# One block instead of two, two early gathers, tail fills on two queues, a Silu table loaded ahead, and the second batch's projection moved up

## Chip, cores and metric

One core of a Trainium2 chip runs the whole kernel. The metric is the time of one execution on the device in microseconds (us); three executions of the kernel before gave 1020.77, 1025.39 and 1026.69, so the median is 1025.39.

## What is computed

A pre-norm transformer layer on 32 batches of 256 tokens of 128 features, in fp32: attention with 16 heads of 8 features, causal, with a bias per head, and then a mixture of experts with 8 experts, of which each token takes two.

```python
x = x + attn(layernorm(x), W_Q, W_K, W_V, W_O)        # 16 heads, causal, linear bias
h = rmsnorm(layernorm(x)) * ln_w
vals, idx = top_k(h @ Wg + bg, 2); w = softmax(vals)
for e in range(8):                                     # F = 512
    y_e = (silu(h @ W1a[e] + b1a[e]) * (h @ W1b[e] + b1b[e])) @ W2[e] + b2[e]
    out += w_e * y_e                                   # w_e is 0 where e was not chosen
x = x + out
```

## The kernel before, in words

The work has two parts, each a block of its own (L323 and L1199): a function for each of the five engines, and where a block ends all engines wait for each other before the next begins.

**Part A** does attention and routing. Its loop (`schedule`, L274) runs over i from -3 to 35, each i with two halves h = 0 and 1, and every engine runs its own `iteration(i, h, even)` in that order: the waits on semaphores alone tie them together. It is a pipeline over batches. Iteration i computes the scores for the row maxima of batch i+1 (`for_max`), the scores for the exponentials of batch i (`for_exp`), projects queries and keys of batch i+2 (`project`), normalises batch i+3 and finishes batch i-2. The scores need queries and keys in a layout that only a trip through DRAM gives. TensorE projects into the bank `X[1]` (L896, L897), ScalarE copies that to `hi` (L548), VectorE computes `lo` (`low_parts`, L607), the queue of SyncE writes both to the DRAM image `roles` (`write_roles`, L412 to L416), and reads them back as `km`, `qm` and `dense` with four transfers for each (`read_masked`, `read_dense`, L389 and L396). TensorE waits for `s1_placed` before the first maxima scores of a batch. In the order of SyncE, for i = -1: the reads of `qm` and `dense` for batch 0, then `write_roles(1)`, then (h = 1) the reads of `km` and `dense` for batch 1. On TensorE, `project` stands behind `for_max(0)`, `for_exp(0)` and `for_max(1)` of its iteration, on VectorE `low_parts` behind `maxima(g, 0)` and `maxima(g, 1)`.

Every second iteration routes two batches (512 tokens, 1024 rows) as one group: VectorE picks the experts and their places, and GpSimd scatters the rows to the DRAM array `expert_inputs` with eight indirect transfers (`send_rows`, L491). There are 16 groups, the last two of which are placed in iterations 33 and 35. The region of an expert starts at a fixed row, and its rows follow in the order in which they were placed. Behind the last group VectorE works out which expert each slot of part B serves (L850 to L887; `routed` counts at L883), and SyncE reads the eight ends of the regions from `tail_row` and fills 512 rows behind each with empty rows, DRAM to DRAM, 264 KB each (L455 to L459).

**Part B** runs the experts in slots of 512 rows (7 of them of 256). For a slot, SyncE gathers rows into `xg` (L1215), TensorE transposes them (L1395), ScalarE and VectorE split them into `xhl` (L1313, L1347), both also split the weights of the expert into `w1_now` (L1292, L1359), TensorE multiplies (L1385), ScalarE applies Silu (L1302), VectorE multiplies (L1333), TensorE applies W2 (L1406), and GpSimd adds the rows to the result (L1256). At its start SyncE waits for all tail fills, for the fill of the empty slots and for all scatters, gathers slots 0 and 1, and then loads `w2` and `b2`:

```python
first_tiles = tiles_of(0, 2)                     # L1216, two register loads
sp.wait_ge(tails_filled, 16 * E)
sp.wait_ge(empty_filled, 16)
sp.wait_ge(scattered, 16 * 2 * TILES)
load(0, 0, 4, first_tiles[0])
load(0, 1, 4, first_tiles[1])
```

Of the kernel before, what the change touches and what calls it, by code (L numbers as in the profile page):

```python
# [15 lines left out]
def build_program(nc, x_in, wq_in, wk_in, wv_in, wo_in, const_f32, const_bf16, const_dense, const_masked, ln_w_in, wg_in, bg_in, w1a_in, b1_in,  # L16
# [9 lines left out]
    P = 128  # L26
# [27 lines left out]
    with ctx:  # L54
# [42 lines left out]
        order_known = sem("order_known")  # L97
        routed = sem("routed")
# [6 lines left out]
        def wait(eng, semaphore, value):  # L105

            if not isinstance(value, int) or value > 0:
                eng.wait_ge(semaphore, value)

        with ExitStack() as part_a:  # L110
# [27 lines left out]
            pk0 = sba("pk0", [P, 2, 2, NG, S], fp32)  # L138
            pk1 = sba("pk1", [P, 2, 2, NG, P], fp32)
# [15 lines left out]
            dropped = sba("dropped", [1, SLOT_TILES + 3], fp32)  # L155
            expert_f = sba("expert_f", [1, SLOT_TILES + 3], fp32)
            tile_f = sba("tile_f", [1, 2, SLOT_TILES + 3], fp32)
            tail_row = sba("tail_row", [1, E], i32)
            last_slots = [sba(f"last_slots{i}", [P, 2, RT], u32) for i in range(2)]
# [5 lines left out]
            xrows = sba("xrows", [P, RT, 2, ROW], fp32)  # L165
# [12 lines left out]
            slot_now = sba("slot_now", [P, 2, RT], u32)  # L178
# [55 lines left out]
            nought = sba("nought", [P, 1], fp32)  # L234
# [55 lines left out]

            def within(n):

                return not isinstance(n, int) or 0 <= n < NB
# [29 lines left out]
            block = part_a.enter_context(nc.Block())  # L323

            @block.sync
            def _(sp):
# [91 lines left out]
                def iteration(i, h, even):  # L418
# [30 lines left out]
                    if isinstance(i, int):  # L449
# [5 lines left out]
                tails = nc.values_load_multi_w_load_instructions(tail_row[0:1, :], [sp.engine], min_val=0,  # L455
                                                                 max_val=E * REGION * CHUNK - CHUNK)[1]
                for e in range(E):
                    sp.dma_start(xs_dram[bass.ds(tails[e], CHUNK), :],
                                 empty_in[e * CHUNK:(e + 1) * CHUNK, :]).then_inc(tails_filled, 16)  # L459

            @block.gpsimd
            def _(pool):
# [21 lines left out]
                def send_rows(i, h):  # L484

                    rows, slots = rows_and_slots(i)
                    pool.wait_ge(slots_ready, i - 3)
                    pool.sem_inc(turn_p, 1)
                    for t in range(2 * h, 2 * h + 2):
                        for choice in range(2):  # L490
                            nc.gpsimd.indirect_dma_start(  # L491
                                xs_dram, bass.IndirectOffsetOnAxis(slots[:, choice, t:t + 1], 0),
                                rows[:, t, choice, :], None).then_inc(scattered, 16)
# [24 lines left out]
            def _(act):  # L518
# [60 lines left out]
                schedule(act, iteration)  # L579

            @block.vector
            def _(dve):
# [196 lines left out]
                def iteration(i, h, even):  # L779
# [10 lines left out]
                    if h == 1 and within(i - 1):  # L790
                        weighted_values(i, 0)
                    pick(0)
# [22 lines left out]
                    if h == 0 and within(i + 2):  # L815
                        low_parts(i + 2)
                    if h == 1 and sends_at(i, even):
                        places_of_rows(i)
# [22 lines left out]
                links = [0]  # L841
# [48 lines left out]
            def _(pe):  # L890
# [98 lines left out]
                def iteration(i, h, even):  # L989
# [22 lines left out]

                    for_max(0)
# [25 lines left out]
                    if h == 0 and within(i + 2):  # L1039

                        wait(pe, oT_ready, 2 * i)
                        if ends:
                            wait(pe, lo_ready, i + 2)
                        pe.wait_ge(xnT_ready, i + 3)
                        project(par)
# [59 lines left out]
        with ExitStack() as part_b:  # L1105
# [93 lines left out]
            block_b = part_b.enter_context(nc.Block())  # L1199

            @block_b.sync
            def _(sp):
# [5 lines left out]
                def load(k, s, n, tile=None):  # L1208
# [9 lines left out]
                sp.wait_ge(tails_filled, 16 * E)  # L1218
                sp.wait_ge(empty_filled, 16)
                sp.wait_ge(scattered, 16 * 2 * TILES)  # L1220
                load(0, 0, 4, first_tiles[0])
                load(0, 1, 4, first_tiles[1])
                sp.dma_start(w2[:, :], w2_in).then_inc(w2_loaded, 16)
                sp.dma_start(b2[:, :], b2_in.rearrange("(a e) d -> a (e d)", a=1)
                             .to_broadcast([P, E * D])).then_inc(w2_loaded, 16)

# [13 lines left out]
            @block_b.gpsimd  # L1240
            def _(pool):
# [18 lines left out]
                pool.wait_ge(x1_stored, 16 * NB)  # L1260
# [21 lines left out]
            @block_b.scalar  # L1282
# [35 lines left out]
            @block_b.vector  # L1318
# [54 lines left out]
            @block_b.tensor  # L1373
            def _(pe):
# [37 lines left out]
                slot_schedule(pe, iteration)  # L1412

# [94 lines left out]
```

## Time and profile before

| | us |
|---|---|
| median of three executions | 1025.39 (1020.77 to 1026.69) |
| the profiled execution | 1023.83 |
| its span, first to last instruction | 1021.7 |
| part A: first expert count final, `routed` | about 638 |
| part B: first matmul of an expert | 658.91 |

TensorE is busy for 909.6 us of the span, 89%. A stretch in which it waits is the place to look for time, and there are two long ones: at the start, up to 80 us, and between the parts, from 628 to 659 us. A line of the timeline gives start, length, engine, line of the kernel, operation, result and operand, and in brackets how long the engine had been idle before and what ended that. "SPq" is the queue of SyncE while it issues a transfer: its length is that of the issue, not of the transfer. In the chain of waits a line "DMA x<-y" runs from the issue to the landing.

### The profile page before, as it was taken

What the parts mean: (1) busy time and instruction counts of PE and PEld (TensorE: products, weight loads), DVE (VectorE), ACT (ScalarE), POOL (GpSimd) and SP (SyncE); (2) the same over time, 40 slices, a digit from 0 to 9 for tenths busy, and PEclk for the clock granted to TensorE, in tenths of its full rate; (3) what the DMA queues carried; (4) which work ended last, traced back from release to release, by engine and by line L of the source; (5) the groups of instructions that cost most, each with busy time, mean ns of one, the idle gap of its engine ahead of it and who ended that gap; (6) DMA issues with size and microseconds to landing.
All of it is one profiled execution on the core that took longest, in us unless ns stands there. A gap on an engine that the chain in (4) does not pass through costs nothing.

```text
span 1021.7 us, 25287 instructions
## 1 busy us (share of the span) xinstructions
PE 909.6 (89%) x7110; PEld 697.8 (68%) x7111; DVE 701.2 (69%) x2047; ACT 520.1 (51%) x1052; POOL 402.4 (39%) x358
## 2 busy tenths in 40 slices
PE   1689999999999999999889971299999999999985
PEld 1456667666666676666567641188888888888884
DVE  4656878888888888888777746166666666666653
ACT  2255555555555555555545530155555555555553
POOL 3000121342243124313402335127766766666664
PEclk8799999999999999999989985599999999999998
DMA  6656656555555555556746342624344344344330
GB/s 180 164 159 183 191 158 171 159 172 152 164 168 159 148 164 170 163 145 169 207 141 178 99 136 100 230 43 62 44 57 63 47 56 63 47 59 56 38 40 6
DMA packets 115193, 125.31 MB, mean 123 GB/s; under 512 B 16436, under 2 KB 85812, under 8 KB 114740
## 3 DMA queue, kind: packets, MB, share of 16 engines
q1 hardware_dynamic: 90600, 107.64, 37.5%
q0 software_dynamic: 24544, 17.07, 12.0%
q8 instruction: 25, 0.41, 0.2%
q14 instruction: 24, 0.20, 0.1%
HBM read 77.19 MB, written 51.80 MB: 126 GB/s over the span
## 4 chain that ended last, share of the span: by engine, by line
PE 71%; issue 7%; DMA 7%; DVE 7%; POOL 3%; SPq 2%; ACT 2%; DVEq 1%; POOLq 0%; ACTq 0%
PE ab_ps L1385 18%; PE sc L936 12%; PE y_psb L1406 11%; PE x L946 5%; PE sc L902 5%; PE sc L905 4%; POOL expert_inputs L491 3%; PE x L949 2%; DMA dense<-roles 2%; PE x L1100 2%; PE x L1062 2%; DMA out_dram<-ys,result_now 2%; PE xt_ps L1395 2%; DVE negmax L621 2%; PE x L966 1%
## 5 line engine op out<-in xcount | busy, mean ns | idle before, releaser
L1256 POOL DMA_INDIRECT out_dram<-ys,result_now x142 | 227.2, 1600 | 149.1 <-DMA out_dram<-ys,result_now 57.9
L621 DVE TENSOR_REDUCE negmax<-sc 128x2 f32<-128x512 f32 (+1 forms) x384 | 245.8, 682 | 50.9 <-PE sc L936 47.0
L528 ACT ACTIVATE pk<-sc 128x512 f32<-128x512 f32 x384 | 209.0, 599 | 65.8 <-PE sc L936 60.0
L1385 PE MATMUL ab_ps<-xhl,w_now 128*128 128x512 f32 (+1 forms) x936 | 221.1, 384 | 8.2 <-DVE hT L1333 5.2
L1385 PEld LDWEIGHTS ab_ps<-xhl,w_now 128*128 128x128 f32 x936 | 163.3, 192 | 38.9 <-DVE w_now L1359 7.6
L1333 DVE SCALAR_TENSOR_TENSOR hT<-ab_ps,bias_now,sa 128x512 f32<-128x512 f32 (+1 forms) x156 | 109.3, 701 | 103.8 <-ACT sa L1302 75.3
L1302 ACT ACTIVATE sa<-ab_ps,bias_now 128x512 f32<-128x512 f32 (+1 forms) x156 | 100.8, 646 | 138.8 <-PE ab_ps L1385 135.9
L936 PE MATMUL sc<-km,dense 128*128 128x512 f32 x384 | 145.6, 460 | 24.6 <-DMA dense<-roles 24.6
L466 POOL TENSOR_SCALAR var_eps<-mean_var 128x2 f32<-128x2 f32 x32 | 6.1, 191 | 354.5 <-DVE mean_var L592 354.5
L936 PE MATMUL sc<-qm,dense 128*128 128x512 f32 x384 | 144.1, 456 | 0.0
L1406 PEld LDWEIGHTS y_psb<-w,hT 128*128 128x128 f32 x1136 | 132.7, 192 | 3.9 <-issue 1.3
L1406 PE MATMUL y_psb<-w,hT 128*128 x1136 | 133.5, 275 | 1.1 <-DVE hT L1333 1.1
L491 POOL DMA_INDIRECT expert_inputs<-xrows,slot_now x112 | 108.9, 973 | 56.7 <-issue 29.9
L534 ACT COPY oT<-x 128x512 f32<-128x512 f32 x64 | 37.5, 585 | 141.6 <-PE x L949 129.4
L905 PE MATMUL sc<-cb 128*128 128x256 bf16 x512 | 100.0, 275 | 1.2 <-DVE negmax L621 1.2
L936 PEld LDWEIGHTS sc<-km,dense 128*128 128x128 f32 x384 | 63.6, 195 | 37.2 <-issue 21.0
L946 PE MATMUL x<-pk,va 128*32 128x256 f32 x1024 | 81.2, 389 | 0.1
L902 PE MATMUL sc<-cb 128*128 128x512 bf16 x256 | 77.8, 386 | 0.0
L936 PEld LDWEIGHTS sc<-qm,dense 128*128 128x128 f32 x384 | 63.5, 192 | 10.9 <-issue 0.3
L905 PEld LDWEIGHTS sc<-cb 128*128 128x128 bf16 x512 | 45.0, 98 | 22.0 <-issue 15.4
L1292 ACT ACTIVATE w_now<-w,ln_w 128x1024 fp32r x39 | 44.5, 1142 | 22.9 <-issue 22.9
L1359 DVE SCALAR_TENSOR_TENSOR w_now<-w,ln_w,w_now 128x1024 fp32r<-128x1024 f32 x39 | 50.3, 1290 | 5.1 <-ACT w_now L1292 4.9
(141 smaller groups left out, 1134.5 us busy)
## 6 DMA issues: line engine op xcount, KB each, us to landing
dense<-roles SPq DMA_DIRECT2D x256, 96.0 KB
roles<-hi SPq DMA_DIRECT2D x64, 256.0 KB
km<-roles SPq DMA_DIRECT2D x128, 96.0 KB
qm<-roles SPq DMA_DIRECT2D x128, 96.0 KB
xg<-expert_inputs SPq DMA_DIRECT2D x32, 264.0 KB, 3.0
roles<-lo SPq DMA_DIRECT2D x32, 256.0 KB
out_dram<-xs SPq DMA_DIRECT2D x32, 128.0 KB, 2.9
w<-in_dram SPq DMA_DIRECT2D x16, 256.0 KB
```

The source lines that it names most:

```text
L491: nc.gpsimd.indirect_dma_start(xs_dram, bass.IndirectOffsetOnAxis(slots[:, choice, t:t + 1], 0), rows[:, t, choice, :], None).then_inc(sca ...
L528: nc.scalar.activation(out.rearrange("p g q -> p (g q)"), bank2(u, b), ACT.Exp).then_inc(exp_ready, 1)
L621: reduce(dst, src, AX.X, ALU.max, negate=True).then_inc(max_ready, 1)
L902: nc.tensor.matmul(bank, ident_bf, pattern, start=True, stop=False, skip_group_check=True)
L905: nc.tensor.matmul(diag, ident_bf, pattern[:, 0:2 * P], start=True, stop=False, skip_group_check=True)
L936: nc.tensor.matmul(bank_of(u, b), dense[:, par, p, w, b if u == 0 else u - 1, block], moving, start=False, stop=True, skip_group_check=Tru ...
L946: nc.tensor.matmul(X[1][32 * head:32 * head + 32, c * S:(c + 1) * S], va[:, par, 0, first_head + head, :], pk0[:, p, c, head, :], start=Tr ...
L1256: nc.gpsimd.indirect_dma_start(out_rows, bass.IndirectOffsetOnAxis(result_now[:, o, t:t + 1], 0), ys[:, o, t, :], None, bounds_check=TILES ...
L1302: nc.scalar.activation(sa[:, c % 2, 0:n[1] * P], ab_ps[c % 2][0][:, 0:n[1] * P], ACT.Silu, bias=bias_now[:, s, c:c + 1]).then_inc(silu_rea ...
L1333: stt(hT[:, s, c, 0:w], ab_ps[c % 2][1][:, 0:w], bias_now[:, s, FC + c:FC + c + 1], sa[:, c % 2, 0:w], ALU.add, ALU.mult).then_inc(h_ready, 1)
L1385: last_i = nc.tensor.matmul(ab_ps[c % 2][ab][:, 0:n[1] * P], w1_now[:, s, wpart, ab, c * P:(c + 1) * P], xhl[:, s, xpart, 0:n[1] * P], sta ...
L1406: last_i = nc.tensor.matmul(y_psb[o][:, t * D:(t + 1) * D], hT[:, o, c, t * P:(t + 1) * P], w2[:, bass.ds(e[0] * F + c * D, D)], start=c = ...
```

## The change

It has four parts. (1) Both parts run in one block, and the buffers that are still being read at the end of part A (`pk0`, `pk1`, `xrows`, the slots, `tail_row` and a few more) get memory of their own. (2) The tail fills are split: SyncE does four, ScalarE the other four on its own DMA queue. The gathers of slots 0 and 1 no longer wait for everything: GpSimd raises `rows_sent` to 1 once the first 14 of the 16 groups have landed, and to 2 when all scatters and fills have. VectorE works out ahead of the 15th group's placement whether expert 0 already has over 512 and over 1024 rows, and SyncE waits for 1 or 2 accordingly. (3) ScalarE runs a Silu on one column behind its part A. (4) In iteration -1, `project` and `low_parts` of batch 1 stand in front of the first scores and the first maxima.

```diff
@@ fill_tails, called by SyncE and ScalarE
+            def fill_tails(eng, queue, first, n):
+                tails = nc.values_load_multi_w_load_instructions(tail_row[0:1, first:first + n], [eng.engine], min_val=0,
+                                                                 max_val=E * REGION * CHUNK - CHUNK)[1]
+                for m, e in enumerate(range(first, first + n)):
+                    queue.dma_start(xs_dram[bass.ds(tails[m], CHUNK), :],
+                                    empty_in[e * CHUNK:(e + 1) * CHUNK, :]).then_inc(tails_filled, 16)
@@ SyncE, end of part A
                 sp.wait_ge(routed, 1)
-                tails = ...
-                for e in range(E):
-                    sp.dma_start(...)
+                fill_tails(sp, nc.sync, 0, E // 2)
@@ GpSimd, send_rows
+                    if isinstance(i, int) and i == NB + 1 and h == 0:
+                        pool.wait_ge(scattered, 16 * 2 * RT * (NB // 2 - 2))
+                        pool.sem_inc(rows_sent, 1)
@@ ScalarE, end of part A
+                nc.scalar.activation(nought[:, :], nought[:, :], ACT.Silu)
+                act.wait_ge(routed, 1)
+                fill_tails(act, nc.scalar, E // 2, E // 2)
@@ VectorE, iteration
+                    ahead = isinstance(i, int) and i == -1
+                    if h == 0 and ahead:
+                        low_parts(i + 2)
                     pick(0)
                     if within(i + 1):
                         maxima(g, 0)
...
-                    if h == 0 and within(i + 2):
+                    if h == 0 and within(i + 2) and not ahead:
                         low_parts(i + 2)
+                    if isinstance(i, int) and h == 1 and i == NB + 1:
+                        ts_(counted[:, :], slot_positions[:, 1:3], float(CHUNK), float(CHUNK), ALU.mult, ALU.add).then_inc(tables_chain, 1)
+                        dve.wait_ge(tables_chain, 1)
+                        ts_(sent_needed[:, :], counted[:, :], next_rows[0:1, 0:1], 1.0, ALU.is_gt, ALU.add)
@@ TensorE, iteration
+                    def project_next():
+                        wait(pe, oT_ready, 2 * i)
+                        if ends:
+                            wait(pe, lo_ready, i + 2)
+                        pe.wait_ge(xnT_ready, i + 3)
+                        project(par)
+                    ahead = ends and i == -1
+                    if h == 0 and ahead:
+                        project_next()
                     for_max(0)
...
-                    if h == 0 and within(i + 2):
-                        ... project(par)
+                    if h == 0 and within(i + 2) and not ahead:
+                        project_next()
@@ SyncE, part B
-                sp.wait_ge(tails_filled, 16 * E)
-                sp.wait_ge(empty_filled, 16)
-                sp.wait_ge(scattered, 16 * 2 * TILES)
-                load(0, 0, 4, first_tiles[0])
-                load(0, 1, 4, first_tiles[1])
+                needed = nc.values_load_multi_w_load_instructions(sent_needed[0:1, 0:2], [sp.engine], min_val=1, max_val=2)[1]
+                for m in range(2):
+                    sp.wait_ge(rows_sent, needed[m])
+                    sp.sem_inc(turn_s, 1)
+                    load(0, m, 4, first_tiles[m])
                 ...
+                sp.wait_ge(rows_sent, 2)
@@ GpSimd, part B
+                pool.wait_ge(scattered, 16 * 2 * TILES)
+                pool.wait_ge(tails_filled, 16 * E)
+                pool.wait_ge(empty_filled, 16)
+                pool.sem_inc(rows_sent, 1)
                 pool.wait_ge(x1_stored, 16 * NB)
```

All `@block_b.` functions become `@block.` functions, and the block is closed at the end of the kernel.

## Rows read from the trace of the kernel before

**Rows 1.** Waits of TensorE over the whole run: us in total, times, longest

```profile
PE xt_ps L1395 <- DMA xg<-expert_inputs: 27.0, 1, 27.0
PE sc L936 <- DMA dense<-roles: 24.6, 5, 12.1
```

**Rows 2.** Chain of waits, the start: start, length, what

```profile
24.57 1.19 PE sc L936 x2
...
30.62 2.72 DMA roles<-lo
...
36.31 5.86 DMA dense<-roles
...
56.94 3.20 DMA dense<-roles
```

**Rows 3.** Timeline of SyncE's queue, the start

```profile
21.45 1.61 SPq L389 DMA_DIRECT2D dense<-roles  x4
29.61 0.38 SPq L412 DMA_DIRECT2D roles<-hi  x1
...
33.49 1.54 SPq L396 DMA_DIRECT2D km<-roles  x4
...
49.53 0.43 SPq L416 DMA_DIRECT2D roles<-lo  x1
54.11 1.55 SPq L396 DMA_DIRECT2D km<-roles  x4
```

**Rows 4.** Timeline of the other engines, the start

```profile
11.75 0.40 ACT L568 COPY xnT<-x 128x256 f32<-128x256 f32 x1
...
28.81 0.58 ACT L548 CAST hi<-x 128x512 fp32r<-128x512 f32 x1 [16.67 <-PE x L897]
...
33.77 2.45 DVE L621 TENSOR_REDUCE negmax<-sc 128x2 f32<-128x512 f32 x4
...
42.30 1.19 PE L936 MATMUL sc<-km,dense 128*128 128x512 f32 x2 [7.61 <-DMA dense<-roles]
```

**Rows 5.** Stretches of 2 us: engines' busy us, PEclk, DMA share, GB/s

```profile
26.00:28.00 2.00, 2.00 (x6) 1.63 (x6) 2.00 (x6) 0.00 (x0) 0.00 (x0) 0.50 0.76 210
28.00:30.00 2.00, 2.00 (x9) 1.13 (x8) 0.94 (x2) 0.58 (x1) 0.00 (x0) 0.64 0.08 29
...
50.00:52.00 2.00, 2.00 (x35) 1.10 (x34) 1.90 (x6) 0.64 (x2) 0.00 (x0) 1.00 0.89 299
```

**Rows 6.** Chain of waits, between the parts

```profile
638.04 0.76 SPq L455
...
646.20 5.15 DMA expert_inputs<-in_dram
...
651.91 3.04 DMA xg<-expert_inputs
```

**Rows 7.** Timeline of all engines, 608 to 665 us

```profile
608.63 0.95 POOL L491 DMA_INDIRECT expert_inputs<-xrows,slot_now  x1 [0.30 <-issue]
...
619.02 1.09 POOL L491 DMA_INDIRECT expert_inputs<-pk,last_slots  x1 [2.23 <-DVEq L755]
...
641.08 5.64 SPq L458 DMA_DIRECT2D expert_inputs<-in_dram  x8
...
649.22 1.15 ACT L1292 ACTIVATE w_now<-w,ln_w 128x1024 fp32r x1 [22.88 <-issue]
...
658.91 2.93 PE L1385 MATMUL ab_ps<-xhl,w_now 128*128 128x512 f32 x6 [2.81 <-DVE w_now L1359]
660.65 1.28 ACT L1302 ACT_TABLE_LOAD   x1 [3.92 <-PE ab_ps L1385]
...
664.02 0.69 ACT L1302 ACTIVATE sa<-ab_ps,bias_now 128x512 f32<-128x512 f32 x1 [0.69 <-PE ab_ps L1385]
```

**Rows 8.** Landing times of the tail fills, line 458

```profile
DMA to landing us min/median/max: 3.6/4.7/5.1
```

**Rows 9.** DMA issues from 490 to 520 us: the fill of the empty slots

```profile
expert_inputs<-in_dram SPq DMA_DIRECT2D x1, 1848.0 KB, 10.3
```

More of the change, by code:

```diff
@@ L97, in build_program @@
         order_known = sem("order_known")
+        rows_sent = sem("rows_sent")
+        counted = sb("counted", [1, 2], fp32)
+        sent_needed = sb("sent_needed", [1, 2], i32)
         routed = sem("routed")
@@ L108, in wait @@
                 eng.wait_ge(semaphore, value)
+        blocks = ExitStack()
+        pk0 = sb("pk0", [P, 2, 2, NG, S], fp32)
+        pk1 = sb("pk1", [P, 2, 2, NG, P], fp32)
+        xrows = sb("xrows", [P, RT, 2, ROW], fp32)
+        slot_now = sb("slot_now", [P, 2, RT], u32)
+        tail_row = sb("tail_row", [1, E], i32)
+        expert_f = sb("expert_f", [1, SLOT_TILES + 3], fp32)
+        dropped = sb("dropped", [1, SLOT_TILES + 3], fp32)
+        last_slots = [sb(f"last_slots{i}", [P, 2, RT], u32) for i in range(2)]
+        nought = sb("nought", [P, 1], fp32)
         with ExitStack() as part_a:
@@ L137, in build_program @@
             maxT = sba("maxT", [4 * NG, 2, S], fp32r)
-            pk0 = sba("pk0", [P, 2, 2, NG, S], fp32)
-            pk1 = sba("pk1", [P, 2, 2, NG, P], fp32)
             oT = sba("oT", [P, 2, NC, S], fp32)
@@ L154, in build_program @@
             second = sba("second", [1, SLOT_TILES + 3], fp32)
-            dropped = sba("dropped", [1, SLOT_TILES + 3], fp32)
-            expert_f = sba("expert_f", [1, SLOT_TILES + 3], fp32)
             tile_f = sba("tile_f", [1, 2, SLOT_TILES + 3], fp32)
-            tail_row = sba("tail_row", [1, E], i32)
-            last_slots = [sba(f"last_slots{i}", [P, 2, RT], u32) for i in range(2)]
             wg = sba("wg", [P, E], fp32)
@@ L164, in build_program @@
             result_row = sba("result_row", [P, TILES, 2], u32)
-            xrows = sba("xrows", [P, RT, 2, ROW], fp32)
             xfT = sba("xfT", [P, RT * P], fp32)
@@ L177, in build_program @@
             slot = sba("slot", [P, 2, RT], fp32)
-            slot_now = sba("slot_now", [P, 2, RT], u32)
             var_now = sba("var_now", [P, RT], fp32)
@@ L233, in build_program @@
             queries_zero = [sem(f"queries_zero{m}") for m in range(2)]
-            nought = sba("nought", [P, 1], fp32)
             first_loaded = sem("first_loaded")
@@ L321, in sends_at @@
                 return not even and (not isinstance(i, int) or 5 <= i < LAST)
-            block = part_a.enter_context(nc.Block())
+            block = blocks.enter_context(nc.Block())
             @block.sync
@@ L454, in _ @@
                 sp.wait_ge(routed, 1)
-                tails = nc.values_load_multi_w_load_instructions(tail_row[0:1, :], [sp.engine], min_val=0,
-                                                                 max_val=E * REGION * CHUNK - CHUNK)[1]
-                for e in range(E):
-                    sp.dma_start(xs_dram[bass.ds(tails[e], CHUNK), :],
-                                 empty_in[e * CHUNK:(e + 1) * CHUNK, :]).then_inc(tails_filled, 16)
+                fill_tails(sp, nc.sync, 0, E // 2)
             @block.gpsimd
@@ L839, in _ @@
                 schedule(dve, iteration)
-                links = [0]
+                links = [1]
                 def link(instruction):
@@ L1038, in iteration @@
                     for_max(1)
-                    if h == 0 and within(i + 2):
[L1041 to L1045, printed above, removed]
+                    if h == 0 and within(i + 2) and not ahead:
+                        project_next()
                     if h == 1 and sends_at(i, even):
@@ L1197, in slot_schedule @@
                 passes(eng, -1, step, loop_step)
-            block_b = part_b.enter_context(nc.Block())
-            @block_b.sync
+            @block.sync
             def _(sp):
@@ L1238, in _ @@
                 sp.wait_ge(x1_stored, 16 * NB)
-            @block_b.gpsimd
+            @block.gpsimd
             def _(pool):
@@ L1280, in _ @@
                     j += 1
-            @block_b.scalar
+            @block.scalar
             def _(act):
@@ L1316, in _ @@
                 slot_schedule(act, iteration)
-            @block_b.vector
+            @block.vector
             def _(dve):
@@ L1370, in _ @@
                 slot_schedule(dve, iteration)
-            @block_b.tensor
+            @block.tensor
             def _(pe):
@@ L1412, in _ @@
                 slot_schedule(pe, iteration)
+            blocks.close()
 def slot_constants(E, TILES):
```

## The prediction

> **What bounds the kernel now.** I began with the page: TensorE is busy for 89% of the span, so time can be won only where it stands still. The table of waits says where [rows 1]: one wait of 27.0 us for the first gather of part B, and five of together 24.6 us for the reads of `dense`, all but a little of it in the first 80 us. Then I followed the chain of waits through both places. In between the iterations follow each other on TensorE, and in part B the slots do, and the change leaves both as they are.
>
> At the start the chain is: projection, `hi`, `lo`, write to the image, read back, scores, and round again. The second projection ends at 28.8, because it stands behind the first scores. `hi` had been waited for by ScalarE for 16.67 us [rows 4]. The image of batch 1 is issued at 29.61 and has landed 2.72 us behind the issue of `lo` [rows 2, 3]. Its reads start at 33.49, and the last of them lands 5.86 us after its issue at 36.31, at 42.17; TensorE, out of work for 7.61 us, goes on at 42.30 [rows 2 to 4].
>
> Between the parts the chain is on SyncE and its transfers: `routed` comes at 638.0, the table of eight ends is read from 638.04 on, the eight fills are issued from 641.08 to 646.72, the last lands at 651.35, the gather is issued at 651.91 and lands at 654.95, and the first expert matmul starts at 658.91, 3.96 us later [rows 6, 7].
>
> **The change, part by part.**
>
> *Projection of batch 1 moved up.* It needs `xnT` of batch 1, which is there at 12.15 [rows 4], and a free `X[1]`, after the first `lo`, at 12.6. TensorE has nothing else to do until the first scores at 24.57 [rows 2], so it costs nothing there; one that could not start would hold up the first scores, but it has 12 us to spare. ScalarE's copy and VectorE's `lo` must wait for the first image to have landed and for what VectorE has ahead of them, a clearing of `km` and the statistics of batch 2; `lo` is there by 19 at the latest, since the reads of batch 0, which wait for the same landing, are all issued by 23.06. The maxima behind it come after the scores of 24.57. SyncE keeps its order: it is busy with the reads of batch 0 until 21.45 + 1.61 = 23.06 [rows 3]. So the three writes of batch 1 go out at 23.1 and not at 29.61, 6.5 us sooner. That is the gain on paper.
>
> But the transfers have a backlog then. In the stretch from 26 to 28 the DMA engines are busy for 0.76 of the time, and from 28 to 30 for 0.08 [rows 5]: the reads of batch 0 and the load of 512 KB of x issued among them keep them busy until about 28 + 0.08 x 2 = 28.2. The three writes, 768 KB, stand behind. At the 299 GB/s of the stretch from 50 to 52, which such a write fills [rows 5], they need 2.6 us; with 0.3 for the landing they are through at 31.1, and the reads of batch 1 start at 31.2, not at 33.49: 2.3 us won, not 6.5. The reads then take as long as they did, 42.17 - 33.49 = 8.68 us [rows 2, 3], for what stands behind them in the queue is the same. They land at 39.9. The bounds: if the writes overtake the backlog, they have landed by 26.8 and 6.3 us are won; if they are as slow as the write of 49.53, whose reads waited until 54.11 (4.6 us) [rows 3], counted from 28.2, 0.6 are left. The reads can be faster, 6.03 us as from 54.11 to 60.14 [rows 2, 3], because less is under way beside them, which would add 2.6. I take 2.6 for this part, 2.3 and a little for that, and from 0.6 to 6.3. VectorE's last maxima before it end at 33.77 + 2.45 = 36.2 [rows 4], so more than 6 could not be used anyway. What is won at 42.30 stays: the next projection stands at the same place of iteration 0, and its chain follows it with the same transfers. TensorE runs these scores at its low level (two in 1.19 us [rows 4]) before and after, as it still stands idle for several us.
>
> *Half the fills on each queue, one block.* SyncE reads four ends instead of eight. The read took 0.76 us, and eight values after it (641.08 - 638.80) / 8 = 0.285 each [rows 6, 7]: its first fill goes out at 639.9. Four at 5.64 / 8 = 0.705 last until 642.8 [rows 7]. Without the meeting of the engines it goes on at once: two tables and four values, at the same 0.76 and 0.285, are 2.7 us. The gather is issued at about 645.5, 6.4 us sooner.
>
> `needed` is 1 for both slots: ahead of the 15th group 14 x 1024 = 14,336 rows have been placed, 1792 for an expert on average, and expert 0 needs 1024. The 14th group's last scatter is issued at 608.63 and the next group's first at 619.02 [rows 7], so GpSimd's new wait between them is met: nothing. VectorE's two small operations there lie in its wait for the counts of TensorE: nothing; uncovered they would be 0.5 us.
>
> Again the gather has the fills before it. They landed 3.6 us after issue at least and 5.1 at most [rows 8]; if the shortest is the first, then from 644.7 to 651.35 seven more landed, 0.95 us each, slower than the 0.705 at which they were issued. So the transfers, not the issuing, set the pace. Issued from 639.9 on over two queues, the first is there at 643.5 and the last at about 643.5 + 6.65 = 650.2, or a little sooner because the queue is never short; I take 649.4. The gather behind them is another 264 KB, 0.9 us at the 299 GB/s of [rows 5]: it lands at 650.3, against 654.95: 4.7 us won. Bounds: unhindered, 645.5 + 3.04 = 648.5, 6.4 won; behind everything, fills included, 650.0 + 3.04 = 653.0, 1.9 won. The Trainium skill (DMA: Bandwidth & Descriptors, "Issuing engines are not separate DMA queues") says that transfers started by different engines run on the same 16 DMA engines, and that starting them from several saves sequencer time alone. By that the split brings 1.2 us at most and the gather stays behind the fills, as taken; were the queues independent, the sum would be 1.7 us better.
>
> ScalarE reads four ends and issues four fills: until 642.8. Then it reads two experts and splits the weights, 1.15 us, done by 646 rather than 650.4 [rows 7]: ahead of the rows, so nothing. `w2` and `b2` go out 6 us sooner behind the gathers, and their use comes 4.7 sooner. From the landing to the first matmul it stays 3.96 us.
>
> *Silu table.* The load of 1.28 us stands before the first Silu [rows 7]. But the next one, at 664.02, waited for TensorE by 0.69 us, and ScalarE's copy between them for TensorE's transposes: the load was hidden. Now it lies at 626, where ScalarE is idle. Zero; if it had been on the path, 1.3.
>
> **Sum.** 2.6 + 4.7 = 7.3 us. Against the profiled execution: 1023.83 - 7.3 = 1016.5. That execution lay 1.6 under the median of the three, so the median to expect is 1018.1. A measurement of this kernel can tell about 0.5% from no change, 5.1 us.
>
> **Rivals.** *A, the queues do not hold back:* both bounds are met, 6.3 + 6.4 = 12.7, 1012.7. For it speaks that the DMA engines' share is 0.76 and not 1 [rows 5]; against it that fills landed later than they were issued. 0.12. *B, the start gives nothing:* the time from 14 to 42 us is a sum of transfers, and a write put forward only delays the reads of its own batch. Then 4.7 stay, 1020.7. For it speaks a last read of 5.86 us against 3.20 later [rows 2]. 0.14. *C, the gathers are not sooner:* `needed` is 2, or the engines move both queues' transfers alike, so that the gather lands with the last of them: 2.6 + 1.9 = 4.5, 1020.9. 0.12. *D, slower:* fills, last scatters and the gather jam each other at 640 to 650. The fill of the empty slots, the same kind of copy, took 10.3 us for 1848 KB [rows 9], 180 KB/us. At that the eight fills last 11.7 us, until 651.6, and the change still wins. It turns to a loss of over 5.1 us once the 2112 KB need more than 22 us, so under 96 KB/us, half of the slowest seen; at 90 the gather lands at 664.1, 9.2 late, less 2.6: 1032. 0.04. The forecast has 0.58.
>
> **The numbers.** Faster by over 0.5%: nearly all of the forecast, A, and of B and C, which lie just under the bound, a third: 0.76. Within: 0.20. Slower: 0.04. Range: the forecast's parts at their low ends, 0.6 + 1.9, and the spread of the median give 1023; A gives 1012.7. I take 1012.5 to 1023.
>
> **What would show it.** In the profile after: the writes of batch 1 issued at 23.1; their reads at about 31.2 (26.9 is A, 33 is B); the first scores of iteration 0 at 39.9. The gather issued near 645.5, less the 2.6 won before, so 642.9, and landed 4.8 us later; the time from `routed` to the first expert matmul 16.2 us instead of 20.9; the table load at 624 and no change in what follows the first Silu. It is wrong if the writes land early, if the gather lands three us after its issue, or if a new wait shows up in iterations 1 to 3 or at the third slot, whose gather now waits for `rows_sent` of 2.

## The result, and the profile after

Over 20 executions of each kernel, the median went from 1026.62 us to 1019.32 us: ratio 0.9929, with a 95% interval from 0.9918 to 0.9940, so 7.3 us faster (6.2 to 8.4). The forecast was 7.3 us. The two profiled executions lie closer together, 1023.83 and 1019.55, 4.3 us apart, and that difference has to be explained as well.

Three words are used below. The image of a batch is its queries and keys in the DRAM array `roles`: two writes of `hi`, one of `lo`, and then the reads. A fill is one of the copies of empty rows. A transfer has landed when its semaphore has counted.

TensorE's waits in the profile after, against [rows 1] (us in total, times, longest):

```profile
PE xt_ps L1431 <- DMA xg<-expert_inputs: 24.0, 1, 24.0
PE sc L961 <- DMA dense<-roles: 20.6, 5, 9.7
```

3.0 us are gone from the first wait and 4.0 from the second. The start, in the queue of SyncE and on TensorE, against [rows 3, 4]:

```profile
21.40 1.61 SPq L402 DMA_DIRECT2D dense<-roles  x4
23.25 0.38 SPq L425 DMA_DIRECT2D roles<-hi  x1
...
24.26 0.43 SPq L429 DMA_DIRECT2D roles<-lo  x1
...
32.73 1.54 SPq L409 DMA_DIRECT2D km<-roles  x4
34.31 1.61 SPq L402 DMA_DIRECT2D dense<-roles  x4
...
45.87 0.40 SPq L425 DMA_DIRECT2D roles<-hi  x1
...
65.55 0.39 SPq L425 DMA_DIRECT2D roles<-hi  x1
```

```profile
38.70 1.19 PE L961 MATMUL sc<-km,dense 128*128 128x512 f32 x2 [4.91 <-DMA dense<-roles]
```

and the chain of waits, against [rows 2]:

```profile
24.26 8.32 DMA roles<-lo
...
35.55 3.01 DMA dense<-roles
```

The image of batch 1 is issued 6.4 us sooner, but the last of the three writes lands 8.32 us after its issue instead of 2.72, at 32.6. Its reads start 0.76 us sooner and then take 5.8 us instead of 8.7. The first scores of iteration 0 stand at 38.70 instead of 42.30.

Between the parts, the chain and the timeline, against [rows 6, 7]:

```profile
645.10 6.42 DMA xg<-expert_inputs
```

```profile
637.86 0.16 DVE L908 CAST tail_row<-next_rows 1x8 int32<-1x8 f32 x1
...
639.71 2.76 ACTq L301 DMA_DIRECT2D expert_inputs<-in_dram  x4
639.86 2.87 SPq L301 DMA_DIRECT2D expert_inputs<-in_dram  x4
...
644.11 1.15 ACT L1328 ACTIVATE w_now<-w,ln_w 128x1024 fp32r x1 [16.62 <-issue]
645.10 1.10 SPq L1245 DMA_DIRECT2D xg<-expert_inputs  x2
...
651.57 1.11 PE L1431 MATMUL xt_ps<-cf,xg 128*128 128x128 f32 x4 [23.99 <-DMA xg<-expert_inputs]
...
655.50 2.92 PE L1421 MATMUL ab_ps<-xhl,w_now 128*128 128x512 f32 x6 [2.81 <-DVE w_now L1395]
657.24 0.69 ACT L1338 ACTIVATE sa<-ab_ps,bias_now 128x512 f32<-128x512 f32 x1 [3.93 <-PE ab_ps L1421]
```

The last fill is issued at 642.2. The landing times of the fills, against [rows 8]:

```profile
DMA to landing us min/median/max: 3.7/6.7/8.8
```

So the last fill lands at 651.0, against 651.35 before, and the gather half a us behind it, at 651.5.

The last operation before `routed` starts at the same time as before (637.86 against 637.85), the gather is issued 6.8 us sooner, but takes 6.42 us to land instead of 3.04, and the first expert matmul comes 3.4 us sooner. In front of the first Silu there is no table load any more.

That routing ends at the same time is strange: where are the microseconds of the start? The issue of the first write of each image gives a clock for the whole of part A. The time won at the 2nd, 3rd, 4th, 5th, 25th and 29th image is 6.36, 2.64, 1.99, 1.78, 2.43 and 2.49 us; at the 30th it is 0.45. In between it is never below 1.0. So in this pair a gain of 1 to 2.6 us lives for 450 us, and nearly all of it goes at one place, in iteration 26, where both kernels pause while the empty slots are filled (the 1848 KB of [rows 9]). The stretches of 2 us (busy us of TensorE, its weight loads, VectorE, ScalarE and GpSimd, then granted clock, DMA share, GB/s; a granted clock of 0.50 is TensorE's lower level, 1.2 GHz, and 1.00 its upper, 2.4 GHz) show what differs there. After:

```profile
514.00:516.00 2.00, 2.00 (x11) 1.91 (x10) 0.74 (x3) 1.09 (x2) 0.00 (x0) 0.50 0.20 46
516.00:518.00 2.00, 2.00 (x8) 1.54 (x8) 0.84 (x4) 0.00 (x0) 0.00 (x0) 0.50 0.33 92
518.00:520.00 2.00, 2.00 (x26) 0.86 (x28) 1.53 (x5) 0.00 (x0) 0.00 (x0) 0.67 0.74 208
```

Before:

```profile
514.00:516.00 2.00, 1.88 (x9) 1.79 (x10) 2.00 (x5) 0.70 (x2) 0.00 (x0) 0.50 0.32 99
516.00:518.00 2.00, 2.00 (x12) 1.81 (x11) 1.12 (x4) 1.26 (x3) 0.00 (x0) 0.61 0.06 12
518.00:520.00 2.00, 2.00 (x25) 1.31 (x28) 1.50 (x6) 0.00 (x0) 0.00 (x0) 1.00 0.37 103
```

TensorE takes up work at 511.74 after and at 514.12 before; the clock is back at its upper level 7.6 us later in the one and 3.4 us later in the other. Four more microseconds of work at 1.2 GHz cost the 2.0 us. The change has nothing there. From the 29th image to the 30th, the eleven profiled executions that have this fill in one piece took 24.89 (before), 26.93 (after), and 25.39, 26.45, 23.96, 24.10, 24.13, 27.41, 23.90, 27.48 and 27.27 in the experiments in their order. The time follows the low stretch of the clock: 23.9 to 24.1 us where it is 3.4 us long, 24.9 to 25.4 where it is 6.8, and 26.4 to 27.5 where it is 10.2. This comes and goes with the execution, and explains 2.0 of the 3.0 us between the profiled pair and the medians.

The start varies as well. Nine profiled executions have the early projection and nothing else that differs at the start (after, e2 to e6, e8, e9, e11 of the experiments below). Their first scores of iteration 0 stand at 38.7 to 39.9, and their 5th image at 82.0 to 85.7, 83.5 on average. The two with the late projection (before and e1) have 84.7 and 86.2, 85.5 on average. So the start's gain is 2.0 us by these eleven, and no single pair of profiles gives it to better than a few us.

### The profile page after: what moved, and what is told of

The parts are those of the page before. It is cut to its first block, busy times and chain, and to the rows that moved or that the text cites. A ratio compares the mean times of both kernels' runs of the same rounds, so it can differ in the third digit from the quotient of the medians.

```text
span 1017.4 us, 25291 instructions
## 1 busy us (share of the span) xinstructions
PE 911.7 (90%) x7110; PEld 697.6 (69%) x7111; DVE 702.0 (69%) x2049; ACT 520.1 (51%) x1053; POOL 401.9 (40%) x358
## 3 DMA queue, kind: packets, MB, share of 16 engines
q0 software_dynamic: 24544, 17.07, 12.3%
## 4 chain that ended last, share of the span: by engine, by line
PE 70%; issue 7%; DVE 7%; DMA 6%; POOL 3%; SPq 3%; ACT 2%; DVEq 1%; POOLq 0%; ACTq 0%
PE ab_ps L1421 18%; PE sc L961 12%; PE y_psb L1442 11%; PE x L971 5%; PE sc L927 5%; PE sc L930 4%; POOL expert_inputs L504 3%; PE x L974 2%; PE x L1131 2%; PE x L1093 2%; DMA roles<-lo 2%; DMA out_dram<-ys,result_now 2%; PE xt_ps L1431 2%; PE x L991 2%; DVE negmax L638 1%
```

## The experiments

All are compared with the kernel before, and each ratio is taken from its executions on the same chip. There are 4 to 12 executions of each experiment. The changed kernel has 0.9929 (0.9918 to 0.9940).

| | median us | ratio (95%) |
|---|---|---|
| e1, projection back | 1021.28 | 0.9959 (0.9942 to 0.9977) |
| e2, projection alone | 1024.51 | 0.9989 (0.9976 to 1.0003) |
| e3, gathers wait for all | 1020.79 | 0.9951 (0.9934 to 0.9969) |
| e4, fills on one queue | 1020.33 | 0.9950 (0.9931 to 0.9970) |
| e5, no Silu ahead | 1017.80 | 0.9918 (0.9901 to 0.9936) |
| e6, fills behind the gathers | 1016.12 | 0.9894 (0.9874 to 0.9914) |
| e7, x later | 1022.88 | 0.9980 (0.9961 to 0.9999) |
| e8, empty fill in pieces | 1011.80 | 0.9855 (0.9835 to 0.9874) |
| e9, fills on ScalarE and GpSimd | 1015.14 | 0.9893 (0.9871 to 0.9915) |
| e10, x behind the reads | 1017.47 | 0.9930 (0.9910 to 0.9949) |
| e11, e8 and e9 | 1007.18 | 0.9834 (0.9807 to 0.9861) |
| e12, e8, e9 and e10 | 1005.05 | 0.9803 (0.9779 to 0.9827) |

### The two places apart

e1 sets `ahead = False` on TensorE and on VectorE:

```diff
VectorE:
-                    ahead = isinstance(i, int) and i == -1
+                    ahead = False
TensorE:
-                    ahead = ends and i == -1
+                    ahead = False
```

> The changed kernel with the projection and low parts of batch 1 back behind the first scores; the rest of the change stays. Theory (the two places are independent and the recorded terms are right): the start gives 2.6 us, so this kernel is 4.7 us faster than the kernel before, ratio 0.9954; its queue issues the image of batch 1 at 29.6 us again, and first scores of iteration 0 stand at 42.3. Rival (the start gives nothing, the transfers' sum sets it): as fast as the changed kernel, 7.3 us faster, ratio 0.993. Rival (the profiled executions are typical, the start's gain is lost again by 524 us): also near the changed kernel.

Measured 0.9959, 4.2 us faster (2.4 to 6.0), first scores of iteration 0 at 42.21. The theory's 4.7 is inside; "the start gives nothing" (0.993) is just outside.

e2 puts that projection and nothing else into the kernel before.

> The kernel before with nothing but the early projection. Theory: 2.6 us faster, ratio 0.9975, the queue writes at 23.2 and the image lands near 32.5, as in the changed kernel. Rival (nothing at the start): ratio 1.000. Rival (the writes overtake the backlog): 6.3 us, 0.9939.

Measured 0.9989: 1.1 us faster, the interval reaching from 2.5 faster to 0.3 slower. The full 6.3 us is excluded, the theory's 2.6 only just, and a gain of nothing is not. Its queue does what was expected: the write issued at 24.27 lands 8.24 us later, and the first scores stand at 39.92. By subtraction (0.9959 to 0.9929) the start gives 3.1 us, by itself 1.1. The uncertainties of the two overlap, and a value between is all that the medians support; the 2.0 of the eleven profiles lies there.

### What holds the first gathers up

e3 lets SyncE wait for `rows_sent` of 2:

```diff
-                needed = nc.values_load_multi_w_load_instructions(sent_needed[0:1, 0:2], [sp.engine], min_val=1, max_val=2)[1]
...
-                    sp.wait_ge(rows_sent, needed[m])
+                    sp.wait_ge(rows_sent, 2)
```

> The changed kernel, but SyncE waits for rows_sent of 2 (all scatters, all fills) ahead of both first gathers. Theory (gathers stand behind the fills in the transfers and gain only the landing of the fills and the second latency): the gather is issued near 650 and lands near 653 instead of 651.5, so 1.5 us slower than the changed kernel, ratio to before 0.994 to 0.995. Rival (the early issue carries the gain): as late as before, 654.6 or later, ratio 0.996 or more.

e4 issues all eight fills on SyncE:

```diff
-                fill_tails(sp, nc.sync, 0, E // 2)
+                fill_tails(sp, nc.sync, 0, E)
...
-                act.wait_ge(routed, 1)
-                fill_tails(act, nc.scalar, E // 2, E // 2)
```

> The changed kernel with all eight fills issued by SyncE, none by ScalarE. Theory (the transfers and not the issuing set the pace): first fill at 641.0, last issued at 646.7, the gather at about 649.3 and landed at 652.5 to 653, 1.2 us later than in the changed kernel, ratio to before 0.994. Rival (the issue on SyncE is what counts): gather issued 3.9 us later and landed 3.9 later, ratio 0.997.

The measure for all of these is the time from the start of `tail_row`, ahead of `routed`: to the gather's issue, to the transposes of its rows, and to the first expert matmul.

| | issue | rows there | first matmul |
|---|---|---|---|
| before | 14.06 | 17.14 | 21.06 |
| after | 7.24 | 13.71 | 17.64 |
| e3 | 11.98 | 14.81 | 18.73 |
| e4 | 11.61 | 14.46 | 18.38 |
| e6 | 2.97 | 6.61 | 13.35 |
| e9 | 2.97 | 6.84 | 10.76 |

Six profiled executions with the gathers and fills of the changed kernel (after, e1, e5, e7, e8, e10) have the rows there after 12.9 to 13.7 us. In e3 the gather goes out 4.7 us later than in the changed kernel and its rows are there 1.1 to 1.9 later; in e4 it is 4.4, and 0.7 to 1.6. So an issue put forward by more than 4 us is worth one to two: the gather stands behind the fills. The times agree, 0.9951 and 0.9950, 2 us slower than the changed kernel, though the intervals overlap. The rivals by which the issue is what counts asked for rows 3 to 4 us later. The Trainium skill (DMA: Bandwidth & Descriptors, "Issuing engines are not separate DMA queues") has transfers of all issuers on the same 16 DMA engines, and the trace agrees: in the changed kernel, with two queues, the fills land after 3.7, 6.7 and 8.8 us (least, median, most), against 3.6, 4.7 and 5.1 with one [rows 8], and the last is there only 0.3 us sooner, though it was issued 4.0 us sooner.

e6 takes the fills out of the gathers' way. SyncE issues none, and ScalarE all eight behind its first split of the weights:

```diff
-                fill_tails(sp, nc.sync, 0, E // 2)
...
-                act.wait_ge(routed, 1)
-                fill_tails(act, nc.scalar, E // 2, E // 2)
...
                     if not mid and nxt:
                         weights()
+                        fill_tails(act, nc.scalar, 0, E)
```

> The changed kernel with no fill on SyncE's queue: ScalarE issues all eight, behind its first split of the weights, so that SyncE gathers slots 0 and 1 right after the slot table. Theory (the gathers are late because of the fills that stand before them in the transfers): gather issued at about 640.6 and landed 3 us later, at 643.6 to 644, first expert matmul at about 648 instead of 655.5, 6 to 8 us faster than the changed kernel, ratio to before 0.986. Rival (the early part waits for something else, the weights or the registers, or the third slot's gather for the late fills): a gain of under 3 us, ratio 0.990 or more, with a new wait at the third slot.

The rows are there 6.61 us after `tail_row`, 6.3 to 7.1 sooner than in the six executions above, as the theory has it. But the first matmul follows only 6.7 us later, not 3.9. The timeline of e6 shows why:

```profile
641.66 6.02 ACTq L301 DMA_DIRECT2D expert_inputs<-in_dram  x8
...
643.75 1.12 PE L1429 MATMUL xt_ps<-cf,xg 128*128 128x128 f32 x4 [16.60 <-DMA xg<-expert_inputs]
647.72 0.59 ACT L1347 CAST xhl<-xt_ps 128x512 fp32r<-128x512 f32 x1 [7.46 <-issue]
```

ScalarE is still issuing when the transposes are done at 644.9, and its copy, which VectorE and TensorE wait for, comes 2.8 us late. The time is 3.6 us under the changed kernel's, between the 6 to 8 of the theory and the rival's less than 3. Both readings were half right: the fills were what held the gathers up, and a new wait took part of the gain, though on ScalarE and not at the third slot. e9 gives four fills to ScalarE and four to GpSimd, behind its last scatters (with a semaphore of their own):

```diff
-                fill_tails(sp, nc.sync, 0, E // 2)
...
-                act.wait_ge(routed, 1)
-                fill_tails(act, nc.scalar, E // 2, E // 2)
...
                     if not mid and nxt:
                         weights()
+                        fill_tails(act, nc.scalar, E // 2, E // 2)
...
+                pool.wait_ge(routed, 1)
+                fill_tails(pool, nc.gpsimd, 0, E // 2)
                 pool.wait_ge(scattered, 16 * 2 * TILES)
```

> The changed kernel with no fill on SyncE: four by ScalarE behind its first split of the weights, four by GpSimd behind its last scatters. Theory (with the fills out of the way the rows are there 6.6 us after routed, and what then held TensorE up in the run with all eight on ScalarE was ScalarE, busy issuing them until 3.9 us after the rows were transposed): ScalarE is free when the transposes are done, the first expert matmul comes 4 us after the rows, 10.6 us behind routed instead of 17.6, 7 us faster than the changed kernel, ratio to before 0.986. Rival (the third slot's gather, which waits for every fill, gives back what is won): ratio 0.989 or more, TensorE waits at the third slot by 3 us or more.

The first matmul is at 10.76 us, 6.9 sooner than in the changed kernel, as expected, yet the time is that of e6, 0.9893: 3.7 us won and not 7. What took it back, in e9:

```profile
649.21 2.93 PE L1423 MATMUL ab_ps<-xhl,w_now 128*128 128x512 f32 x6 [2.81 <-DVE w_now L1397]
...
661.05 0.66 PE L1433 MATMUL xt_ps<-cf,xg 128*128 128x128 f32 x4 [1.07 <-DMA xg<-expert_inputs]
```

The gather of the third slot waits for all fills and comes 1.07 us late, which is the rival's mechanism at a third of its size. The clock is back at its upper level at 655.3, 10.0 us after the first transposes, against 7.7 in the profile of the changed kernel: some 2 more us at the low level, so 1 us of work. The first multiplication with W2 is 24.49 us after `tail_row`, against 29.44 there and 28.5 to 29.4 in the six executions, so 4.0 to 4.9 are won at that point. What is left to the 3.7 is within the intervals.

### The table load

e5 leaves the Silu behind part A out.

```diff
-                nc.scalar.activation(nought[:, :], nought[:, :], ACT.Silu)
```

> The changed kernel without the Silu behind part A. Theory (the table load is hidden by the next Silu's wait for TensorE): the load of 1.28 us stands before the first Silu again and the time is that of the changed kernel within 0.3 us, ratio to before 0.993. Rival (it was on the path): 1.3 us slower, 0.9942.

```profile
654.79 1.28 ACT L1337 ACT_TABLE_LOAD   x1 [3.91 <-PE ab_ps L1420]
```

The load is back, and the time is 0.9918 (0.9901 to 0.9936, five executions), not slower than with it away, and the rival's 0.9942 is outside: the load was hidden, as the forecast had it.

### The backlog at the start

e7 issues the 512 KB of x for batches 4 to 7 behind the three writes of batch 1, e10 behind the reads of batch 1:

```diff
e7:
+                    if h == 0 and i == -1:
+                        load_x(XB, XB, x_loaded[1])
e10:
+                    if h == 1 and i == -1:
+                        load_x(XB, XB, x_loaded[1])
both:
-                    if h == 1 and 1 <= i + 3 < NB // XB:
+                    if h == 1 and 2 <= i + 3 < NB // XB:
```

> The changed kernel with the load of batches 4 to 7 of x (512 KB) issued behind the three writes of batch 1 instead of among the reads of batch 0. Theory (the writes of batch 1 land late, 8.3 us after their issue, because of the backlog before them): 512 KB less before them at about 190 KB/us lets them land 2.7 us sooner, at about 29.8, and the first scores of iteration 0 come at 36 to 37 instead of 38.7: 2 us faster than the changed kernel, ratio to before 0.991. Rival (the sum of all transfers sets the time): the x transfer then delays the reads of batch 1 by as much, ratio 0.993.

> The changed kernel with the load of batches 4 to 7 of x issued behind the reads of batch 1. Theory (which transfer stands before which decides, not the sum): the writes of batch 1 land near 30.2, as in the run with x behind the writes, and their reads have nothing of x before them and take the 5.8 us of the changed kernel, so the first scores of iteration 0 stand at 36.2 instead of 38.7: 2.5 us faster than the changed kernel, ratio to before 0.9905. Rival (the sum, or an x transfer that follows within a few us holds back the reads just the same): first scores at 40 or later, ratio 0.994 or more.

The chain of waits, e7 and then e10:

```profile
23.78 6.43 DMA roles<-lo
33.18 8.44 DMA dense<-roles
```

```profile
23.80 6.62 DMA roles<-lo
33.39 3.67 DMA dense<-roles
```

In both the image lands at 30.2 to 30.4 and not at 32.6, so the backlog is real and x was 2.3 us of it. In e7 the reads of batch 1 have x right before them, their last lands 8.44 us after its issue, and the first scores come at 41.76: all lost again, and more. In e10 they come at 37.20, sooner than in any of the nine executions with x at its old place (38.7 to 39.9). So it is the order of the transfers, and e7 behaves as its rival said. But e7's median, 0.9980, is 5 us slower than the changed kernel, where the rival gave 0.993, and its profile, at 1016.22 the fastest of its eleven executions, does not show where: its 5th image is 2.0 us behind the changed kernel's. That part stays open. And e10's median is 0.9930, that of the changed kernel. In its profile the images are 2.8 and 3.3 us ahead of the changed kernel at the 3rd and 4th, 0.3 at the 5th. On TensorE:

```profile
54.87 0.84 PE L963 MATMUL sc<-km,dense 128*128 128x512 f32 x2 [2.84 <-DMA dense<-roles]
75.27 0.76 PE L963 MATMUL sc<-km,dense 128*128 128x512 f32 x2 [3.21 <-DMA dense<-roles]
```

In e10 the last write of the 4th image, issued at 63.23, took 4.35 us to land, against 2.42 in the changed kernel. That looks like the cause and is not: there the second write of `hi` took 1.94 us to issue instead of 0.46, and from the first write to the reads the two differ by 0.45 us only (5.52 against 5.07). In e2 the same write took 4.29 us, and nothing was lost.

What the executions that lose time here share is the clock. In e10 it fell once more, from 75.8 to 79.2. Such a fall behind the 4th image is in five of the fourteen profiles, e5, e8, e9, e10 and e12, and in them the 5th image follows the 4th after 19.0 to 20.4 us; in the other nine it is 16.3 to 17.6. The wait of TensorE just before it was 1.8 to 3.2 us in the five and 0.7 to 2.0 in the nine. In e5, e8 and e9 x was not moved. So the loss isn't shown to be the price of moving x, and e10's interval, from 0.9910 to 0.9949, leaves room for the 1.5 us won at its first scores.

### The pause in iteration 26

e8 replaces the fill of 1848 KB in one transfer by seven of 264 KB, one in each iteration from 26 on:

```diff
-                        sp.dma_start(xs_dram[E * REGION * CHUNK:, :], empty_in[E * CHUNK:, :]).then_inc(empty_filled, 16)
+                    if h == 0 and NB - 6 <= i < NB - 6 + EMPTY_TILES:
+                        m = i - (NB - 6)
+                        sp.dma_start(xs_dram[(E * REGION + m) * CHUNK:(E * REGION + m + 1) * CHUNK, :],
+                                     empty_in[(E + m) * CHUNK:(E + m + 1) * CHUNK, :]).then_inc(empty_filled, 16)
...
-                pool.wait_ge(empty_filled, 16)
+                pool.wait_ge(empty_filled, 16 * EMPTY_TILES)
```

> The changed kernel with the fill of the empty slots, 1848 KB at once in iteration 26, cut into seven pieces of 264 KB in iterations 26 to 32. Theory (that bulk copy holds back whatever VectorE waits for at 503 to 510 us, rows or instructions, and the clock falls in the pause): the pause of 6.9 us on VectorE and 5.9 on TensorE is gone and with it the low clock behind it, 6 to 9 us faster than the changed kernel, ratio to before 0.986. Rival (the pause belongs to the end of the loop, at iteration 26, whatever is transferred): the pause stays and the time does not change, 0.993.

Measured 0.9855, from four executions: 7.6 us faster than the changed kernel, 14.9 faster than before. VectorE's longest wait between 495 and 530 us, in the changed kernel:

```profile
DVE xrows L701 <- issue: 6.9, 1, 6.9
```

and in e8:

```profile
DVE xrows L704 <- issue: 1.0, 1, 1.0
```

The clock doesn't fall any more, and from the 29th image to the 30th it is 17.85 us instead of 23.9 to 27.5 (18.4 and 17.6 in e11 and e12, which have the pieces too).

What VectorE waited for can be read from the trace, though the views put the time down to "issue". Ahead of `xrows` it stands in `wait(dve, scattered, 64 * (i - 4))` (L680 of the kernel before), which holds the buffer back until its last scatter has landed. The trace's records of that semaphore, some of which are missing, do not let one count, but they give times:

| | last scatter issued | large copy landed | last record of `scattered` | VectorE goes on |
|---|---|---|---|---|
| before | 503.59 | 512.34 | 512.73 | 512.86 |
| after | 501.11 | 510.12 | 510.35 | 510.47 |
| e8 | 502.60 | (in pieces) | 505.95 | 506.08 |

In all fourteen profiles VectorE goes on 0.12 or 0.13 us after a record of `scattered`. In the eleven with the fill in one piece the last scatter takes 8.0 to 9.2 us from its issue and lands 0.2 to 0.4 us behind the copy; in the three with pieces it takes 3.2 to 3.9. So the large copy holds the scatters back, as the theory's first reading had it. Its second reading, late instructions, finds no support: no packet of an instruction queue starts or ends in the pause in any of the eleven. The edit changes the size of a copy and spreads the copies over seven iterations at once; which of the two matters is not separated.

e11 is e8 and e9 together, e12 is e8, e9 and e10.

> The changed kernel with both: the empty slots filled in seven pieces, and the tail fills on ScalarE and GpSimd. Theory (two places that have nothing to do with each other): the gains add, 7 us and 7 us below the changed kernel, ratio to before 0.979. Rival (the tail fills late give nothing): 0.9855, as the pieces alone.

> The run with the pieces and the fills on ScalarE and GpSimd, with the load of batches 4 to 7 of x behind the reads of batch 1 as well. Theory from the run that moved x alone (its first scores of iteration 0 came 1.5 us sooner, but by the fourth image all was given back to later landings and the low clock): no gain in the median, ratio to before 0.983, like the run without it, and the fourth image at 82 to 83 us. Rival (what is won at the start stays): 1.5 to 2.5 us faster, 0.981.

e11 has 0.9834. The gains do not add to the expected 0.979, because e9's own was 3.7 us and not 7; the measured ones give 0.9819 (0.9855 x 0.9893 / 0.9929), and that lies inside the interval. e12 has 0.9803, 3 us below e11, with overlapping intervals. Its 5th image is at 82.96, where the expectation had it, but its median lies nearer to the rival's 0.981 than to 0.983. Whether moving x gives anything stays open. Both beat the kernel before and the changed kernel; e12 is the fastest, 1005.05 us against 1024.48 for the kernel before beside it.

## Why the prediction came out, and which of its steps did not

**The total** was 7.3 us and is 7.3, and the closeness is luck. In the medians the start gives 1.1 to 3.1 us (2.6 forecast) and the second place 4.2 (4.7 forecast). The terms were reached through steps that missed in opposite directions.

**The writes** went out at 23.25 (23.1 forecast) and landed at 32.6 (32.1 to 32.9 in the nine executions), not at 31.1. The backlog held, and e7 and e10 show that x was 2.3 us of it. What was mis-sized is the rate behind it. The 299 GB/s are those of the fullest stretch of another write; in the changed kernel the DMA engines moved less:

```profile
28.00:30.00 2.00, 2.00 (x6) 1.11 (x6) 2.00 (x4) 0.00 (x0) 0.00 (x0) 1.00 0.78 236
30.00:32.00 2.00, 2.00 (x10) 1.01 (x10) 1.90 (x6) 0.36 (x1) 0.00 (x0) 1.00 0.58 203
```

From 28.2 on the writes took 4.4 us and not 2.9. The working had that price as its lower bound, the 4.6 us of the write of 49.53, and took the better rate from a stretch of that same write. The 0.3 for the landing had no row either: that write landed at 53.95, while the DMA engines were busy for only 0.04 of the time from 52 to 53.

**The reads**, left at 8.68 us, took 5.8, and 2.8 of the 3.6 us won at the first scores came from them. In the nine executions they took 5.8 to 7.1. Their duration had been taken from before, for the same transfers stand behind them, and the shorter one was named only as a bound. Why they are quicker no run shows. The first scores came at 38.70 instead of the 39.9 of the forecast (38.7 to 39.9 in the nine). Of the 3.6 us, 2.64 were left at the next image, because the clock stays low there for the same 6.8 us and more of the work now falls into it; the prediction had said that what is won there stays. So the term of 2.6 has its size by a sum of errors.

**The gather** went out after 7.24 us (7.5 forecast) and stood behind the fills, but its rows were there 13.7 us after `tail_row`, and 12.9 to 13.7 in six executions, not 12.3: the term of 4.7 was too large. It is 3.4 in the profiled pair and 3.2 to 4.3 over all. The step that missed is the last fill, taken to land at 649.4 and the gather 0.9 behind it. It landed at 651.0, 0.3 us sooner than before, and the gather 0.5 behind it: on two queues the fills came in no faster than on one. In the medians the whole of the second place is 4.2 (e1).

**The Silu table** costs and gives nothing, as forecast (e5). VectorE's two operations, costed at nothing, had no run of their own, but the traces show them covered: `place`, which waits for TensorE's counts, starts 0.78 us after the start of its last operation before them (`var_now`) in both kernels. GpSimd's last scatter goes out at 642.96 instead of 641.70. Its new wait was not tested by itself, and TensorE does not wait at the third slot.

**Rivals.** A (no backlog) is excluded by both landings and by e2. B (the start gives nothing) has the right mechanism in e7 but not in the changed kernel; by its time alone e2 leaves it room, e1 and the eleven profiles speak against it. C had two conditions. Its first, that `needed` is 2, is excluded by the issue after 7.24 us. Its second, that the gather lands with the last fill, is nearly what happened. Only its price was wrong, 1.9 us, as it gave the gather a full latency behind the fills; that is e3, and by its rows e3 wins 2.3 over before. The difference between the two orders is 1.1 to 1.9 us by the rows and not 2.8. D needed a copy rate under 96 KB/us; the eight fills were through 11.3 us after the first issue, 2112 KB at 186 KB/us.

**Missing from the working** was that the clock's return after a pause varies from one execution to the next. It moves every comparison of one profile with another, here by 2.0 us; whether it moved the medians was not tested.

## To carry to other kernels

A transfer issued sooner is not there sooner if another stands before it: for each transfer that a change moves up, list what is still under way at its new time of issue, and consider moving that, as e6 and e9 did. When two profiles differ, compare time stamps of one repeated operation over the whole run before explaining the parts: that showed a loss 475 us away from any edit. Look for pauses where everything stops at once; the one at iteration 26 was worth as much as the whole change and took a few lines. When a view puts such a wait down to "issue", look at the wait in the code and at the times of its semaphore.

## What was not expected of the hardware

After a pause, TensorE took up work at the low level and stayed on it, in the same place of programs that are alike there, for 3.4 us in one execution and 7.6 in another; the low stretch in iteration 26 was 3.4, 6.8 or 10.2 us long in the eleven executions. The three writes of an image land at different times in different rounds, the same ones in every kernel: from the last issue to the landing it is 4.4 us for the 3rd image in all fourteen profiles and 2.4 to 2.7 for the 5th, with no more than 16 KB of other transfers beside either in the kernel before. And one copy of 1848 KB from DRAM to DRAM kept the scatters issued beside it from landing for 8.0 to 9.2 us, where they take 3.2 to 3.9 beside copies of 264 KB.
